# The lower rows' scores are issued later in each window, behind their P V

## The edit

In the windows from the third on, the upper rows' scores stand at positions 2 and 3 (after the denominators, where a window has them). Before, the lower rows' scores stood at the same positions 2 and 3 and their P V at 4 and 5. Now the lower rows' P V stands at 6 and 7 and their scores at 8 and 9; positions 2 to 5 go to the ring. In the first two windows, where there is no P V yet, the upper rows' scores stand at 0 and 1, and the lower rows' move from 2 and 3 to 8 and 9. A window now has at least 10 positions in place of 6.

```diff
         def lower_attention(w):
 
-            if w < NGR:
-                yield from scores(1, w)
+            if w >= 2:
+                yield from pv(1, w - 2)
             else:
                 yield False
                 yield False
-            if w >= 2:
-                yield from pv(1, w - 2)
+            if w < NGR:
+                yield from scores(1, w)
...
-                if end is None and p >= first + 6:
+                if end is None and p >= first + 10:
                     break
...
-                if first + 2 <= p < first + 6:
+                if first + 6 <= p < first + 10:
                     next(low, None)
                 elif inside or (taken < len(ended) and now > ended[taken] + 2):
                     inside = not next(ring)
```

## The computation

```python
xn = layernorm(x)
# attention, per head (hd = 64), pmask is 1 inside a block of 8 positions
# (of each 64), sigmoid(inter_palace_weight) between blocks
attn = softmax((q @ k.T) * hd ** -0.5 * pmask)
s = attn @ v                                   # q, k, v = xn @ Wq.T, xn @ Wk.T, xn @ Wv.T
W1q = clip(round(W1 / (mean(abs(W1)) + 1e-5)), -1, 1)      # 4096 x 1024, W2 likewise
h = relu(xn @ W1q.T + b1)
g = silu(h @ W2q.T + b2)
out = x + s * g
```

## Where the time went without the edit

| | before |
|---|---|
| time, median of 2 runs | 1097.93 us (1093.45 to 1102.42) |
| profiled execution, its own time | 1092.9 us |
| its span, slowest core | 1091.3 us (cores 1084.7 to 1091.3) |
| TensorE busy (matmul) | 975.2 us, 89%, 13684 matmuls |
| VectorE busy | 707.4 us, 65% |
| ScalarE busy | 644.1 us, 59% |
| matmuls of units (L377), P V (L534), scores (L509), denominators (L555) | 8128, 2048, 2048, 496 |
| one exponential (L682), 512 of them | 1022 ns |
| busy from 300 to 400 us: TensorE, VectorE, ScalarE | 92.5, 65.7, 64.8 us |

### Profiler output for the unedited kernel

One profiled execution on the slowest core, in us unless ns is written; L12 is line 12 of the kernel. 1 busy time (PEld: TensorE's weight loads), 2 busy tenths in 40 slices (PEclk: granted clock), 3 DMA queues, 4 the chain that ended last, 5 costly groups with the idle time before them and its releaser, 6 DMA issues.

```text
span 1091.3 us, 34807 instructions; the slowest of 8 cores (1084.7 to 1091.3 us)
## 1 busy us (share of the span) xinstructions
PE 975.2 (89%) x13684; PEld 600.2 (55%) x13684; DVE 707.4 (65%) x1013; ACT 644.1 (59%) x777; POOL 27.3 (3%) x54
## 2 busy tenths in 40 slices
PE   2998877998899999998989999998998899999998
PEld 1444444656566656565555665665556566544443
DVE  3867767997567666665645677665555567662387
ACT  2666555886566666666666666666666666414432
POOL 0000000000000000000000000000000000010300
PEclk9999988999999999999999999999999999999999
DMA  8596655653111021112011201111110111162494
GB/s 194 157 250 209 202 182 174 195 180 131 40 41 41 21 43 38 41 31 51 21 41 31 50 24 39 36 46 41 40 32 22 41 35 31 56 193 78 123 335 161
DMA packets 30717, 100.87 MB, mean 92 GB/s; under 512 B 3680, under 2 KB 3680, under 8 KB 30304
## 3 DMA queue, kind: packets, MB, share of 16 engines
q1 hardware_dynamic: 20800, 75.56, 21.9%
q0 software_dynamic: 5152, 14.68, 6.5%
q10 hardware_dynamic: 4608, 8.39, 2.0%
HBM read 96.52 MB, written 8.39 MB: 96 GB/s over the span
## 4 chain that ended last, share of the span: by engine, by line
PE 66%; issue 13%; ACT 10%; DVE 7%; DMA 2%; DVEq 1%; ACTq 0%; SPq 0%; POOLq 0%
PE PS L377 25%; PE PS L368 13%; PE PS L509 13%; PE PS L534 10%; ACT arena L682 9%; PE PS L555 3%; DVE arena L787 2%; PE PS L467 1%; DMA arena<-wvb 1%; DVE arena L853 1%; DMA arena<-xP 1%; DVE arena L838 1%; PE PS L429 1%; DVE arena L816 1%; DVE arena L786 0%
## 5 line engine op out<-in xcount | busy, mean ns | idle before, releaser
L377 PE MATMUL PS<-arena 64*64 64x512 bf16 x8128 | 665.9, 380 | 9.0 <-DVE arena L779 3.8
L682 ACT ACTIVATE arena<-PS 128x1024 bf16<-128x1024 f32 x512 | 495.7, 1022 | 174.4 <-PE PS L509 170.0
L377 PEld LDWEIGHTS PS<-arena 64*64 64x64 bf16 x8128 | 401.8, 107 | 129.8 <-issue 34.1
L534 PE MATMUL PS<-arena 64*64 64x512 bf16 x2048 | 317.9, 380 | 8.5 <-DVE arena L843 3.8
L509 PE MATMUL PS<-arena 64*64 64x512 bf16 x2048 | 230.9, 386 | 68.1 <-ACT arena L682 50.9
L853 DVE TENSOR_TENSOR arena<-arena 128x1024 bf16<-128x1024 bf16 x256 | 174.9, 684 | 46.1 <-ACT arena L682 45.8
L509 PEld LDWEIGHTS PS<-arena 64*64 64x64 bf16 x2048 | 79.1, 105 | 177.5 <-issue 171.4
L368 PE MATMUL PS<-arena 128*128 128x512 bf16 x656 | 147.8, 379 | 0.0
L534 PEld LDWEIGHTS PS<-arena 64*64 64x64 bf16 x2048 | 123.2, 106 | 33.1 <-issue 20.8
L707 ACT ACTIVATE arena<-PS,arena 128x512 bf16<-128x512 f32 x86 | 59.1, 687 | 103.4 <-PE PS L377 53.3
L368 PEld LDWEIGHTS PS<-arena 128*128 128x128 bf16 x656 | 64.0, 98 | 77.8 <-issue 0.8
(11 more groups left out here) (48 smaller groups left out, 364.3 us busy)
## 6 DMA issues: line engine op xcount, KB each, us to landing
arena<-w1b SPq DMA_DIRECT2D x16, 1024.0 KB, 6.8
arena<-w2b SPq DMA_DIRECT2D x16, 1024.0 KB, 7.2
arena<-w1b SPq DMA_DIRECT2D x32, 512.0 KB, 3.5
arena<-w2b SPq DMA_DIRECT2D x32, 512.0 KB, 3.5
arena<-xP SPq DMA_DIRECT2D x16, 512.0 KB, 4.7
arena<-xT POOLq DMA_DIRECT2D x32, 256.0 KB, 8.5
outT<-arena ACTq DMA_DIRECT2D x32, 256.0 KB, 5.0
arena<-wvb POOLq DMA_DIRECT2D x2, 1024.0 KB, 15.9
```

The costliest lines, as they stand in the source:

```text
L377: mm = e.matmul(bank(BANK[u])[64 * m:64 * m + 64, :], stationary[c][rows, 64 * m:64 * m + 64], moving[c][rows, :], start=(r == 0 and c == ...
L534: mm = e.matmul(bank(4)[64 * hh:64 * hh + 64, :], vt[rows, col:col + 64], pt[g % PR][rows, 1024 * k + 512 * hh:1024 * k + 512 * hh + 512], ...
L682: e.activation(out=pt[g % PR].rearrange("p (k h c) -> p k h c", k=2, h=2)[:, :, r, :], in_=PS[:, 1024 * r:1024 * r + 1024].rearrange("p (k ...
```

## Measured

New time over old: 0.876, so faster.

The kernel after takes 962.16 us (median of 2 runs, 961.55 to 962.78) where the kernel before took 1097.93 us: a ratio of 0.876, with a 95% interval of 0.861 to 0.892. Beside the experiments the kernel before measured 1094.5 and 1095.0 us.

A forecast was written before the change was run, and what follows sets the result against it. Neither engine was full in the 869 us of attention windows: TensorE and ScalarE waited for each other. With 718 us of positions, about 150 us were lost; two thirds back, about 105 us, gave 992 us, range 950 to 1050.

The forecast's parts named there:

- the two mechanisms: Attention windows: upper scores no longer queue behind waiting lower scores; units' lower halves end earlier, so evictions come earlier.
- The upper scores' second half stands behind the waiting lower scores: TensorE's queue in attention windows: no new exponential starts until the old two end; window 4.03 us against 2.71.
- The units end about four positions earlier: Attention windows: units' lower halves end about four positions earlier, so the eviction ahead of the exponentials comes earlier.
- The sum: Attention windows: 3,180 positions at 2.71 us per 12 make 718 us, so about 150 of 869 us are lost.
- two thirds come back: Share of the about 150 us lost in the attention windows that the change was expected to recover, about 105 us.
- The window of 2.71 us: Attention window from P V to P V without the wait for exponentials, used to price 12 positions.
- the 105 us: Expected gain in the attention windows: two thirds of the about 150 us lost.
- a rest to the early windows: Loss expected to stay: in-order work of ScalarE and VectorE, denominators and early windows with weights' absolute sums on VectorE.
- The 175 us that the scores' weight loads sit idle: TensorE's idle time at scores' weight loads, set beside the about 150 us lost as near it.
- ScalarE and VectorE would be busy about three quarters of the time: Attention windows after the change: both engines' busy share, up from 65%.
- The strongest way to the other side: In-order ScalarE waits for lower scores 6 positions later, some 120 windows: 1123 us; slower by over 2%: chance 0.04.
- the 1.15 us: What ScalarE now loses to the wait, about 1.15 us, against 1.36 us for lower scores 6 positions later.

## Review

### Why the prediction was right, and where its reasons were not

The forecast was 992 us in a range of 950 to 1050, and 962 us were measured: right in direction and near in size, with the two mechanisms in the wrong order of weight.

**The main cause is that the lower halves of the units end earlier in a window, so that ScalarE no longer stands at evictions and denominators ahead of its exponentials.** In each window (about 2.6 us of TensorE's issue in 12 positions, one step for the upper and one for the lower 64 rows in each) the lower rows take their own scores and P V in four fixed positions, and in the others they finish the units that the upper rows began, 8-step tiles of a projection or of the feed-forward part. ScalarE works in order: the eviction of such a unit, then the two exponentials. Before, the closed positions were 2 to 5. The lower half of a unit could start at 6 and end at 1 of the next window; but one extra step of the ring (the threshold of the second weights) put the last step at 2, which was closed, so it ran at 6, and that stayed so for 198 windows. With the closed positions at 6 to 9 the same step moves the end only from 1 to 2. The kernel before, with nothing but window 57 made one position longer, so that the ring catches up, took 1003.5 us in place of 1094.5; with the first windows caught up as well (six positions more in window 1) it took 986.8 us in place of 1095.0. That is 108 of the 133 us, without any change to the order of scores and P V. ScalarE's waits for units and denominators were 129.9 us before, 32.7 us in that run and about 8 us after the change; TensorE's named waits for exponentials in that run nearly vanish (us in total, times, longest; first the kernel before):

```profile
PE PS L509 <- ACT arena L682: 50.9, 121, 1.8
PE PS L509 <- ACT arena L682: 1.9, 7, 0.5
```

How much falls to which part depends on which is taken first, because the two gains overlap. The windows from 58 to 255 took 653 us before and 547 after, 106 us less. The early end alone brought 90 of these, and 56 when it came on top of the new order; the new order (with units ending at 5 there, not at 6) brought 50 alone and 16 on top of the early end. VectorE, which evicts the other units, stood at late units too, 228.5 us before and 89.6 after; but of TensorE's waits only some 20 us are put down to its evictions before and 13 after. That the way led through ScalarE is read from these waits; no run changes one engine's evictions alone.

Point by point:

- *The upper scores' second half stands behind the waiting lower scores, so that no exponential can start until the old two are over.* True, but it is the smaller part: with only P V and scores of the lower rows exchanged, the kernel took 1070.5 us, 24 us less than before, at a distance of two positions that has a hole of its own; and between the old order with early units (986.8 us) and the kernel after (962.2 us) there are 25 us, 16 of them from window 58 on. In the old order the loop of scores and exponentials takes 1.94 us for the pair and 0.77 us until the next can start, 2.71 us a window; TensorE needs 2.59. The waits of TensorE for exponentials that the forecast read as a fault of this order were mostly the tail of a late eviction: in 4.03 us windows ScalarE had stood about a microsecond or more at the eviction (L707) first. ScalarE in the kernel before, in such a window and in the 2.71 us window behind it:

```profile
503.32 0.69 ACT L707 ACTIVATE arena<-PS,arena 128x512 bf16<-128x512 f32 x1 [0.99 <-PE PS L377]
503.90 1.93 ACT L682 ACTIVATE arena<-PS 128x1024 bf16<-128x1024 f32 x2
506.61 1.94 ACT L682 ACTIVATE arena<-PS 128x1024 bf16<-128x1024 f32 x2 [0.77 <-PE PS L509]
```

- *The units end about four positions earlier, so that the eviction comes earlier.* Right (6 to 2, and 7 to 3 in the first windows), and named only as a second reason; it is the first. Where the end hardly moved, in windows 28 to 57, the change brought 3 of 100 us.
- *The sum: 3,180 positions at 2.71 us for 12 are 718 us, so 150 of 869 us are lost, and two thirds come back.* The term that was mis-sized is the floor. The window of 2.71 us that was taken for an undisturbed one was itself held by the loop of 1.94 + 0.77 us. A window without holes takes 2.59 us, so the positions are worth 3,180 x 2.59 / 12 = 686 us, and 183 us were lost. Of these 130 came back, 71%, and the 105 us were too few because of what the share was taken from. That the share of two thirds was close is luck, since nothing was given for it. Of the 53 us that are still lost, 38 lie before window 58 (191 us for 712 positions, which are worth 154): the forecast had left a rest to the early windows, though no run shows what holds them.
- *The 175 us that the scores' weight loads sit idle measure the loss.* They do not: they fell to 92 us in the old order with early units, where the windows gained 109 us, and to 24 us after the change, where the windows gained only 21 us more. On the profile's page before, the scores' matmuls themselves sat idle 68.1 us.
- *ScalarE and VectorE would be busy about three quarters of the time.* About right: in the stretch from 300 to 400 us they are at 77 and 80%, and from 600 to 700 us at 82 and 75%.
- *The strongest way to the other side, ScalarE held up by lower scores that come six positions later, 1.36 us in place of about 1.15 us in some 120 windows, so 1123 us.* It did not come, and the forecast gives no row for the 1.15 us. ScalarE does still wait for scores, 307 times in place of 161, but 138.7 us in all in place of 170.0, and next to nothing waits for it in turn: among TensorE's waits for these exponentials one of 1.5 us is left, where there were 121 of 50.9 us in all.
- One thing the forecast did not name: with the scores out of the way, late evictions still hold TensorE, now at the next units' PSUM banks. In the kernel after, with the units made to end at position 5 again from window 60 on, the time was 1020.0 us, 58 us up, and such waits rose from 8.5 to 36 us, nearly all for evictions by VectorE.

The Trainium skill, in "Perfetto Trace Analysis", section "Optimization Strategy", says that a gap which repeats for a stretch on the engine that should be saturated can mean too little SBUF or PSUM for the next tile. Here the gaps of the 4.03 us windows were closed with the buffers as they were, by one more position in one window; whether more buffers would have closed them too, no run tests. The Trainium skill, in "Perfetto Trace Analysis", section "Identifying the Most-Contended Engine", judges TensorE's headroom by the share of its peak rate that the matmuls reach and by the busy share of weight loads, not by the busy share of matmuls. The two busy shares do not rank these two kernels: the old order with early units has 61% for weight loads and 94% for matmuls at a span of 984 us, and the kernel after 59% and 94% at 959 us.

### What to carry to other kernels

When work is issued in a fixed pattern of positions, ask of each stream at which position it ends, and which engine waits for that end ahead of more urgent work in its queue; a stream without slack keeps a delay of a single step for as long as the pattern lasts, and closed positions right behind its end multiply it. Before a pattern is rearranged, give the late stream one spare position and see what that alone is worth. And take the floor of a stage from a window that is bound by nothing else: the fastest window in a disturbed trace may be the loop of the next bound.

### What the runs showed that was not expected

A single added position (0.22 us) in one window of 256 took 91 us off the time (1094.5 to 1003.5 us). And a step of the lower rows that stands one position behind the step of the upper rows it waits for costs 0.12 us each time (0.33 us from start to start in place of 0.21), while three positions behind (the lower P V at positions 4 and 5) the same wait did not show in a window of 2.59 us.
